# Attention units loaded during the projection stage, and a new order of score, row and value products on TensorE

## What was changed

Three things. (1) The stored pieces and the semaphores of loads and stores now live as long as the attention block; the prepare stage loads units 0 and 1 behind the stores of block 3, and units 2 and 3 behind those of block 5. The end of the prepare stage doesn't wait for the stores to land; the core's SP does. b0 no longer copies stand-in entries or loads two units too many. (2) b1: the value product of most steps is made in two halves of 256 queries, one behind scores 0 and 2, one behind scores 1 and 3, with row pairs behind each half. (3) a0 and a1: whole value products; the parts of a step are scores 0 and 2, a row pair, score 1, a row pair, score 3, the value product.

```diff
+EARLY = {3: (0, 1), 5: (2, 3)}
+FIRST_UNITS = sum(EARLY.values(), ())
...
-def beside_of(steps, rows):
-    parts = [(s, part, (BW - q0) * cost) for s, (_, _, q0, _) in enumerate(steps) for part, cost in enumerate((2, 2, 4))]
+def beside_of(steps, rows, weights):
+    parts = [(s, part, (BW - q0) * cost) for s, (_, _, q0, _) in enumerate(steps) for part, cost in enumerate(weights)]
...
+def load_unit(sp, A, scratch, u, loaded):
+    q = u % RING_Q
+    for h in range(2):
+        for first, count in ((0, 3), (3, 2), (5, 1)):
+            r0 = HALF * h + D * first
+            sp.dma_start(A["K"][q][r0:r0 + D * count, :, :],
+                         scratch["k"][u, h, 0:count, :, :, :].rearrange("c d r n -> (c d) r n")).then_inc(loaded[q], 16)
+        for t in range(NTERM):
+            r0 = HALF * h + D * t
+            sp.dma_start(A["Q"][q][r0:r0 + D, :, :], scratch["q"][u, h, Q_TERMS[t], :, :, :]).then_inc(loaded[q], 16)
...
 # attention_prepare, SP
-            for p in range(2):
-                sp.sem_inc(stored[p], store_done)
-            with sp.Fori(0, NB // 2) as i:
-                for p in range(2):
...
-            for p in range(2):
-                sp.wait_ge(stored[p], store_done * (NB // 2 + 1))
+            for n in range(NB):
+                i, p = n // 2, n % 2
...
+                if n in EARLY:
+                    for half in range(2):
+                        sp.wait_ge(stored[half], store_done)
+                    if latent:
+                        sp.wait_ge(pads_ready, 2)
+                        sp.wait_ge(zeros_ready, RING_Q)
+                    for u in EARLY[n]:
+                        (load_latent_unit if latent else load_unit)(sp, A, scratch, u, loaded)
...
 # attention_prepare, ACT
-                        act.wait_ge(stored[p], store_done * (i + 1))
+                        act.wait_ge(stored[p], store_done * i)
...
 # attention_core
-    HEAD_OF = (0, 2, 1, 3)
-    every, early, split_step = beside_of(steps, rows)
+    PARTS = ((0, 2), (1,), (3,), ()) if causal else ((0, 2), (1, 3), ())
+    VALUE = len(PARTS) - 1
+    every, early, split_step = beside_of(steps, rows, (4, 4, 0, 0) if causal else (4, 0, 4))
...
-            load(0)
-            load(1)
             move_maxima(0)
+            for half in range(2):
+                sp.wait_ge(stored[half], 16 * 6 * (NB // 2))
...
+                lo, hi = q0 if first else BW // 2, BW if second else BW // 2
                 for j in range(HG):
-                    mm = pe.matmul(acc[VW * j:VW * (j + 1), q0:BW], A["V"][u % 2][:, kt, j, :],
-                                   prob[:, s % RING_P, j, q0:BW], start=kt == 0, stop=last)
-                mm.then_inc(pv_done, 1)
+                    mm = pe.matmul(acc[VW * j:VW * (j + 1), lo:hi], A["V"][u % 2][:, kt, j, :],
+                                   prob[:, s % RING_P, j, lo:hi], start=kt == 0, stop=last and second)
+                if second:
+                    mm.then_inc(pv_done, 1)
...
+            def in_halves(s):
+                return not causal and len(values[s]) == 1 and steps[values[s][0] % NS][2] < BW // 2
...
+                    for part, heads in enumerate(PARTS):
+                        for j in heads:
...
+                        if part == 0 and len(values[s]) > 1:
+                            value_at(u, values[s][0], general)
+                        elif part == 0 and in_halves(s):
+                            value_at(u, values[s][0], general, second=False)
+                        elif part == VALUE and values[s]:
+                            value_at(u, values[s][-1], general, first=not in_halves(s))
...
 # latent_core, SP
-            load(0, 0, 0)
-            load(1, 1, 0)
-            stands = [("ql", UNITS), ("ql", UNITS + 1), ("kl", UNITS), ("kl", UNITS + 1), ("qr", UNITS), ("qr", UNITS + 1), ("kr", B)]
-            for name, entry in stands:
-                sp.dma_start(scratch[name][entry], scratch[name][0]).then_inc(stand_in, 16)
-            sp.wait_ge(stand_in, 16 * len(stands))
...
 # attention
+        kept = semaphores(nc, ctx, nm)
+        A["pieces"] = {n: sb("pieces" + n, [r, 2, 3, BW], BF16) for n, r in (("q", P), ("k", P), ("r", R_ROWS))[:3 if L["latent"] else 2]}
+        A["loaded"], A["stored"] = [kept(f"loaded{b}") for b in range(RING_Q)], [kept("stored0"), kept("stored1")]
```

More of the change, by code:

```diff
@@ L133, in before_in_ring @@
     return x - slots if x >= slots else -1 - (uses - 1 - x) % slots
-def beside_of(steps, rows):
-    parts = [(s, part, (BW - q0) * cost) for s, (_, _, q0, _) in enumerate(steps) for part, cost in enumerate((2, 2, 4))]
-    beside = [[[] for _ in range(3)] for _ in steps]
+def beside_of(steps, rows, weights):
+    parts = [(s, part, (BW - q0) * cost) for s, (_, _, q0, _) in enumerate(steps) for part, cost in enumerate(weights)]
+    beside = [[[] for _ in weights] for _ in steps]
     left = [sum(w for _, _, w in parts[k + 1:]) for k in range(len(parts))]
@@ L159, in beside_of, with load_latent_unit @@
     return beside, early, parts[split_at][0]
+def load_unit(sp, A, scratch, u, loaded):
[8 more added lines that the diff above has]
+            sp.dma_start(A["Q"][q][r0:r0 + D, :, :], scratch["q"][u, h, Q_TERMS[t], :, :, :]).then_inc(loaded[q], 16)
+def load_latent_unit(sp, A, scratch, u, loaded):
+    q = u % RING_Q
+    for t in range(NTERM):
+        for name, dst, piece in (("ql", A["Q"], Q_TERMS[t]), ("kl", A["K"], K_TERMS[t])):
+            sp.dma_start(dst[q][D * t:D * (t + 1), :, :],
+                         scratch[name][u, :, piece, :].rearrange("(j d) n -> d j n", d=D)).then_inc(loaded[q], 16)
+        r0 = R_ROW + 4 * t
+        sp.dma_start(A["Q"][q][r0:r0 + 4, :, :],
+                     scratch["qr"][u, :, Q_TERMS[t], :].rearrange("(j d) n -> d j n", d=4)).then_inc(loaded[q], 16)
+        one = scratch["kr"][u // G, :, K_TERMS[t], :]
+        sp.dma_start(A["K"][q][r0:r0 + 4, :, :], one.unsqueeze(1).broadcast_to([4, HG, S])).then_inc(loaded[q], 16)
 def over_blocks(eng, first, ahead, rest_of):
@@ L226, in attention_prepare @@
         turned = {n: sb("turned" + n, [r, BW]) for n, r in parts if n in roped}
-        pieces = {n: sb("pieces" + n, [r, 2, 3, BW], BF16) for n, r in parts}
+        pieces = A["pieces"]
         if suffix:
@@ L243, in attention_prepare @@
         third_ready = {n: sem("third_" + n) for n, _ in parts}
-        stored = [sem("stored0"), sem("stored1")]
+        stored, loaded = A["stored"], A["loaded"]
         dve_chain, pads_ready, zeros_ready = sem("dve_chain"), sem("pads_ready"), sem("zeros_ready")
@@ L287, in _ @@
-            for p in range(2):
-                sp.wait_ge(stored[p], store_done * (NB // 2 + 1))
+            for n in range(NB):
+                i, p = n // 2, n % 2
+                if not latent:
+                    for name in "qk":
+                        sp.wait_ge(third_ready[name], n + 2)
+                        for c in range(3):
+                            sp.dma_start(
+                                scratch[name][i * G:(i + 1) * G, :, c, :, :, p * BW:(p + 1) * BW].rearrange("u h d r n -> (u h) (d r) n"),
+                                pieces[name][:, p, c, :]).then_inc(stored[p], 16)
+                for dst, name, first, rows, entries in stores:
+                    sp.wait_ge(third_ready[name], n + 2)
+                    sp.dma_start(
+                        scratch[dst][i * entries:(i + 1) * entries, :, :, p * BW:(p + 1) * BW].rearrange("u r c n -> (u r) c n"),
+                        pieces[name][first:first + rows, p]).then_inc(stored[p], 16)
+                if n in EARLY:
[6 more added lines that the diff above has]
+                        (load_latent_unit if latent else load_unit)(sp, A, scratch, u, loaded)
@@ L629, in attention_core @@
         for s in range(NS):
[L630 to L633, removed]
+            for part, heads in enumerate(PARTS):
+                for j in heads:
+                    number("exp", (u, s, j))
                 for kind, b in beside(u, s, part):
@@ L654, in attention_core @@
             low_ready, low_stored, floors_loaded = sem("low_ready"), sem("low_stored"), sem("floors_loaded")
-        loaded = [sem(f"loaded{b}") for b in range(RING_Q)]
+        loaded, stored = A["loaded"], A["stored"]
         v_loaded = sem("v_loaded")
@@ L668, in probs_ready @@
         def probs_ready(u, s):
-            return st_no["exp", (u, s, HEAD_OF[-1])] + 1
+            return st_no["exp", (u, s, HG - 1)] + 1
         def over_units(eng, body):
@@ L690, in _ @@
         def _(sp):
[L691 to L700, removed]
             def move_maxima(v):
@@ L708, in move_maxima @@
                         sp.dma_start(A["Q"][v % RING_Q][to:to + 1, :, :], mT[at:at + HG // 2 * KT, v % 2, :]).then_inc(m_loaded[v % 2], 16)
-            load(0)
-            load(1)
             move_maxima(0)
+            for half in range(2):
+                sp.wait_ge(stored[half], 16 * 6 * (NB // 2))
             def body(u, general):
```

(61 more changed lines are left out.)

## The computation

```python
x = x + _L0_attn_a_ref(_layernorm(x), ...)   # a0: causal
x = x + _L0_ffn_ref(_layernorm(x), ...)      # f0
x = x + _L0_attn_b_ref(_layernorm(x), ...)   # b0: causal, latent (small) projections, rotary part, clip
x = x + _L0_ffn_ref(...)                     # f0
x = x + _L1_attn_a_ref(...)                  # a1: causal, own softmax with a floor
x = x + _L1_ffn_ref(...)                     # f1
x = x + _L1_attn_b_ref(...)                  # b1: not causal, rotary
x = x + _L1_ffn_ref(...)                     # f1

w = einsum('bhqd,bhkd->bhqk', q, k) / sqrt(8)
w = softmax(where(causal, w, -inf))          # b1: no mask
a = einsum('bhqk,bhkd->bhqd', w, v)
out = a @ Wp + bp
```

## Where the time went without the edit

| what | value |
|---|---|
| median time | 4502.54 us (4492.24 to 4507.74) |
| the profiled execution | 4479.87 us, span 4478.1 us |
| PE busy | 3603.7 us (80%) |
| DVE busy | 2702.5 us (60%) |
| ACT busy | 2840.4 us (63%) |
| POOL busy | 1524.0 us (34%) |
| mean granted TensorE clock | 0.899 |

### Profiler output for the unedited kernel

One profiled execution on the slowest core, in us unless ns is written; L12 is line 12 of the kernel. 1 busy time (PEld: TensorE's weight loads), 2 busy tenths in 40 slices (PEclk: granted clock), 3 DMA queues, 4 the chain that ended last, 5 costly groups with the idle time before them and its releaser, 6 DMA issues. The chain is left out here.

```text
span 4478.1 us, 68559 instructions
## 1 busy us (share of the span) xinstructions
PE 3603.7 (80%) x22280; PEld 1824.0 (41%) x22426; DVE 2702.5 (60%) x4383; ACT 2840.4 (63%) x5382; POOL 1524.0 (34%) x1662
## 2 busy tenths in 40 slices
PE   3888877965998797588885399994788888739998
PEld 2233335741222575233321377772122222237776
DVE  5776646444666644667764744446888888474444
ACT  3566655754887475266663278872577777628887
POOL 0121214742222275222221078881000000008887
PEclk8799987987999699799997599997799999959999
DMA  3010100014322000211000100002000000010000
GB/s 97 23 30 23 30 1 20 0 31 92 64 50 43 20 0 18 57 30 29 25 23 1 43 1 1 0 7 78 15 21 18 16 22 16 1 43 1 1 0 19
DMA packets 81822, 113.42 MB, mean 25 GB/s; under 512 B 25830, under 2 KB 59532, under 8 KB 80244
## 3 DMA queue, kind: packets, MB, share of 16 engines
q1 hardware_dynamic: 81144, 109.67, 9.3%
q0 software_dynamic: 384, 0.08, 0.0%
HBM read 79.26 MB, written 29.94 MB: 24 GB/s over the span
## 5 line engine op out<-in xcount | busy, mean ns | idle before, releaser
L1852 POOL TENSOR_TENSOR f_low<-f_hs,f_high 128x512 fp32r<-128x512 f32 x832 | 1073.7, 1293 | 503.3 <-ACT f_high L1803 466.8
L1838 DVE TENSOR_TENSOR f_hs<-f_h,f_psS 128x512 f32<-128x512 f32 x832 | 572.1, 688 | 713.2 <-ACT f_h L1809 708.3
L974 DVE TENSOR_REDUCE a_halfmax<-a_row 128x2 f32<-128x1024 f32 (+3 forms) x768 | 705.3, 955 | 307.0 <-PE a_row L813 154.2
L935 ACT ACTIVATE a_prob<-a_st 128x512 f32<-128x512 f32 (+3 forms) x1536 | 645.6, 497 | 265.3 <-PE a_st L873 264.4
L1809 ACT ACTIVATE f_h<-f_psH,f_b 128x512 f32<-128x512 f32 x832 | 572.6, 688 | 268.2 <-PE f_psH L80 268.1
L974 DVE TENSOR_REDUCE b_halfmax<-b_row 128x2 f32<-128x1024 f32 x512 | 601.4, 1220 | 133.3 <-PE b_row L803 133.3
L935 ACT ACTIVATE b_prob<-b_st 128x512 f32<-128x512 f32 x1024 | 533.0, 606 | 139.5 <-PE b_st L873 138.2
L1803 ACT ACTIVATE f_high<-f_hs 128x512 fp32r<-128x512 f32 x832 | 518.0, 623 | 1.5 <-DVE f_hs L1838 0.9
L873 PE MATMUL a_st<-a_Q,a_K 51*128 51x512 bf16 (+3 forms) x1536 | 359.5, 339 | 122.9 <-ACT a_prob L935 113.7
L78 PE MATMUL f_psY<-f_high,f_W2h 128*128 128x512 f32 x832 | 403.9, 485 | 2.6 <-POOL f_low L1852 2.6
L773 POOL TENSOR_SCALAR_AFFINE_SELECT a_prob<-a_prob 128x512 f32<-128x512 f32 x256 | 162.6, 635 | 608.6 <-ACT a_prob L935 608.6
(11 more groups left out here) (350 smaller groups left out, 4792.2 us busy)
## 6 DMA issues: line engine op xcount, KB each, us to landing
a_Q<-scratch_q SPq DMA_DIRECT2D x384, 32.0 KB
f_stage<-in_f_W SPq DMA_DIRECT2D x4, 2304.0 KB
b_Q<-scratch_ql SPq DMA_DIRECT2D x108, 64.0 KB
b_K<-scratch_kl SPq DMA_DIRECT2D x108, 64.0 KB
scratch_q<-a_piecesq SPq DMA_DIRECT2D x48, 128.0 KB
scratch_k<-a_piecesk SPq DMA_DIRECT2D x48, 128.0 KB
a_K<-scratch_k SPq DMA_DIRECT2D x64, 96.0 KB
b_Q<-scratch_q SPq DMA_DIRECT2D x192, 32.0 KB
```

What stands on the lines that cost most here:

```text
L935: nc.scalar.activation(prob[:, s % RING_P, j, q0:BW], st[n % ST][:, q0:BW], ACT.Exp, scale=scale).then_inc(st_read, 1)
L974: nc.vector.tensor_reduce(halfmax[:, v % 2, pr::HG // 2, qt, half], row[n % RS][:, :, 0:width], AX_X, ALU.max).then_inc(row_read, 1)
L1838: nc.vector.tensor_tensor(hs[:, k % RA, :], h[:, k % RA, :], psG[(NE * p + e) % 2][:, :], ALU.mult).then_inc(hs_ready, 1)
L1852: nc.gpsimd.tensor_tensor(low[:, k % RH, :], hs[:, k % RA, :], high[:, k % RH, :].bitcast(F32), ALU.subtract).then_inc(low_ready, 1)
```

## Measured

Run time went down by 3.0%.

The changed kernel takes 4369.73 us (4360.69 to 4372.77, 4 runs) against 4504.85 us (4492.24 to 4507.74) before: a ratio of 0.9702, 95% interval 0.9678 to 0.9726, some 135 us less. Its mean granted TensorE clock was 0.899; the 20 runs of the same kernel that were timed beside the experiments had 0.889 to 0.896 and took 4495.77 to 4516.4 us, the lower the clock the longer as a rule. So the profiled execution before is a short one with a high clock.

The account below looks back on a forecast made before the run. Bounds: load waits at core starts, then TensorE and ScalarE waiting for each other in turn, VectorE's row maxima close behind in b1. Sum: 4502.5 - 48 - 40 - 24 is about 4390 us, range 4340 to 4450 us.

Parts of the forecast that it names:

- both core terms: The b1 core: some 40 us off by halving the value product; the a0 and a1 cores: some 24 us off.
- Early loads take 48 us off the starts of the cores: Core starts: TensorE waits 70 us together for units 0 and 1; loading them before the projections end nets about 48 us.
- a little is given back: Prepare stage, most in b0: 36 to 48 issues per pair of units hold SP up ahead of the next stores.
- Halving b1's value product gives a third of ScalarE's wait, 40 us: b1 core: halves let two scores out in between, saving about 37 us of 600, some 40 us in the core.
- VectorE is close behind as the next bound: b1 core: VectorE's row maxima come next as the bound, so only about a third of ScalarE's wait was counted.
- The causal cores give 24 us together: a0 and a1: moved row pairs cut waiting by 5 to 6% of 350 us, some 24 us scaled to both cores.
- The two reasons given: a0 and a1: a row pair between scores 1 and 3 fills bank waits; none stands between value product and next scores.
- The split of score pairs that ran side by side costs: Slower case: halves and the split score pair cost TensorE some 0.3 us in each of 640 steps, about 4640 us; slower 0.04.
- The longer-lived semaphores cost 1 or 2 us per block: Attention blocks: the longer-lived semaphores add another 1 or 2 us to each, counted within the net 48 us off.

## Review

### Why the prediction came out as it did

The forecast was 4390 us (4340 to 4450); the kernel took 4369.73 us, inside the range. But that it came so near was luck: the early loads missed in one direction, both core terms in the other. The main cause of the measured 135 us is the new order of TensorE's list in three cores: with it alone the kernel took 4351.66 us, 158 us less than before.

- *Early loads take 48 us off the starts of the cores.* This step failed, in sign. With the early loads alone the kernel took 4514.76 us against 4505.63 us; added to the new orders they cost 18 us. The four waits of TensorE for loads, 70 us together, did go. But of the starts I had left only 3 to 5 us each, and TensorE now stood 15.25, 22.76, 1.34 and 16.25 us in the same places, for the end of the stage or for work that begins behind it. What I called "a little is given back" was the larger term: 36 to 48 issues on SP, 13 us in a0 and 26 us in b0, stand ahead of the stores that free the pieces buffer, and ScalarE stood 12.77 and 23.38 us for them. I had seen the issues but hadn't set them against the period of a block, 5.5 us in a0 and 10.1 us in b0, nor counted that units 2 and 3 bring as many issues again, ahead of the last stores. With one unit at a time loaded behind the same blocks, and two units in all, the kernel took 4312.23 us, 39 us below the new orders alone: near the forecast size, with another schedule.
- *Halving b1's value product gives a third of ScalarE's wait, 40 us.* The mechanism was right, the term too small: b1 got 69.2 us shorter. ScalarE's wait fell by two thirds (111.7 to 37.8 us in 600 us, 138.2 to 46.7 us in the whole core), as the steps seen have no stretch without a score that is longer than what the three score banks hold: 1.5 us until the next score is ready, against 1.7 us of exponentials waiting. The whole product put elsewhere in the step left b1 at 775.4 us.
- *VectorE is close behind as the next bound.* It is: a row maximum took 1.22 us, or 6.88 us for six back to back, and two are made per step, so 2.3 us, where a step of 2.24 us was seen. TensorE's row products wait 84.6 us of 600 for VectorE (49.5 before), and VectorE is busy for 518.6 us of 600 (495.0 before). But it left more room than the third of ScalarE's wait that I counted.
- *The causal cores give 24 us together.* The term was too small by half: 28.9 and 25.1 us by the traces. The sum itself had slipped: 5 to 6% of 350 us is 17.5 to 21 us, and scaled to two cores of 510 us that is 51 to 61 us, not 24; worked out rightly, the stated share would have met the measured 54 us. The two reasons given, a row pair in the gap between scores 1 and 3 and none between the value product and the next scores, are both needed. With the first alone a core took 502 to 507 us instead of 484; with both pairs in one place it took 529 to 539 us, more than before the change. A part of the gain came by a term that I had put at nothing, the granted clock of TensorE: the two cores together ran 54 us less at its lower level, 1.2 GHz. One of these cores, with the old order, took 509.0 us with 48.5 us at that level and 521.1 us with 75.9 us, 0.44 us longer per us. By that rate some 24 of the 54 us came with the clock; this is an estimate, and no run separates it from the shorter waits.
- *The split of score pairs that ran side by side costs.* It may, but no run measured it by itself.
- *The longer-lived semaphores cost 1 or 2 us per block.* It wasn't told apart from the rest.

The PSUM page of the Trainium skill (PSUM — Partial Sum Buffer, Engine vs sequencer instructions) says that the queues of ScalarE, VectorE and GpSimd are strict first in, first out, and that matmuls start and complete in program order. The trace agrees: with the whole value product between the score pairs of b1, the next score started 1.54 us behind the one before it, and no later score overtook the product. The page DMA: Bandwidth & Descriptors of the Trainium skill (Rules for kernel authors) advises to issue a transfer early and wait on it late. Here that alone made the kernel 9 us slower (4514.76 against 4505.63 us): issued 36 to 48 at a time, the loads held up the stores behind them. With 18 to 24 at a time, and half as many in all, it paid, 39 us.

### What to carry to other kernels

Before moving transfers earlier, list what stands behind them in the issuing engine's list, and set the issues' own time (here 0.34 us each) against the slack of that list. Batches of 13 and 26 us made ScalarE wait 12.77 and 23.38 us for the next store; batches of 6 and 8 us, about the period of a block, still made it wait 5.73 and 5.27 us, and the kernel gained. Where one engine feeds another through a few buffers, find the longest stretch of its list without a feeding instruction and compare it with what the buffers hold: cutting one 1.0 us product in two was worth 69 us although its halves were busy for 40 us more. Moving filler work helps only if it doesn't pile up in one place. Before two traces are compared stage by stage, compare the granted clock of the stage.

### What the runs showed of the hardware that was not expected

An issue on SP took 0.30 us in all but one of the first 34 of a batch of 48 small loads in b0's prepare stage, and 0.6 to 1.8 us in eleven of the last fourteen. The next batch of 48 in the same stage went through in 18 us without it, so the number of issues alone doesn't bring it about; the cause stays open. A value product of 256 columns for four heads occupied TensorE for 0.57 us from start to next start, against 1.00 us for 512: halving cost 0.14 us a step, and paid. a1's core with the old order took 509.0 us in the kernel before and 521.1 us in the kernel with the early loads alone, with the same busy times on VectorE and ScalarE and 12 us more on TensorE; its granted clock was 0.95 and 0.93. The clock went with the order of the work: in a0's and a1's cores it was 0.96 to 0.98 in every trace with the new order, and 0.92 to 0.95 in every trace with another one.
